# Token transposes of a transformer layer with experts: from TensorE to DMA transposes on SP's queue

**Profile.** How to read it: one execution, slowest core, us unless ns; L and a number is a source line. 1 busy time by engine, 2 the same in 40 slices (tenths; PEclk the granted TensorE clock), 3 DMA queues, 4 the chain that set the end, 5 groups by cost and what they waited for, 6 DMA issues and landing times.

```text
span 3962.3 us, 61377 instructions; the slowest of 8 cores (3944.7 to 3962.3 us)
## 1 busy us (share of the span) xinstructions
PE 3640.9 (92%) x23602; PEld 2170.6 (55%) x23602; DVE 1175.3 (30%) x2180; ACT 1141.7 (29%) x2355; POOL 802.9 (20%) x766
## 2 busy tenths in 40 slices
PE   5676788999989999999999999999999998889987
PEld 2232344444556676767666666767676644444443
DVE  3222455653211111111111111111111007760786
ACT  1121232223312222222222222222222335553454
POOL 0000011110012112121212122121212004540554
PEclk9787899999999999999999999999999999999998
DMA  9999999980241716226161251614311407870776
GB/s 185 153 167 162 153 173 171 121 130 19 70 141 49 245 49 213 81 69 224 57 236 52 96 194 65 229 59 170 123 54 53 151 16 253 264 249 1 232 247 217
DMA packets 166363, 554.24 MB, mean 140 GB/s; under 512 B 41792, under 2 KB 42048, under 8 KB 161472
## 3 DMA queue, kind: packets, MB, share of 16 engines
q0 software_dynamic: 94560, 322.74, 35.6%
q1 hardware_dynamic: 71520, 227.57, 17.1%
HBM read 978.94 MB, written 204.47 MB: 299 GB/s over the span
## 4 chain that ended last, share of the span: by engine, by line
PE 68%; DMA 19%; DVE 8%; issue 3%; POOL 1%; ACT 1%; another core or an unknown queue 1%; DVEq 0%; SPq 0%; POOLq 0%; ACTq 0%
PE pb L644 24%; PE pb L627 24%; DMA xa<-x 11%; DMA r<-y_scr,pos_i 4%; PE pb L528 4%; PE pb L548 4%; PE pb L561 4%; PE pb L602 3%; DVE oldf L1094 3%; DVE r L1094 2%; DVE asc L945 2%; PE pb L616 2%; DMA gw_sb<-gw 1%; PE pb L473 1%; DMA xn_scr<-spare 1%
## 5 line engine op out<-in xcount | busy, mean ns | idle before, releaser
L644 PE MATMUL pb<-r 128*128 128x512 bf16 x4544 | 993.8, 379 | 0.0
L858 ACT ACTIVATE r<-pb,b1g 128x256 bf16<-128x256 f32 x1136 | 477.3, 470 | 1569.3 <-PE pb L627 1569.3
L644 PEld LDWEIGHTS pb<-r 128*128 128x128 bf16 x4544 | 442.0, 98 | 520.6 <-issue 2.2
L627 PE MATMUL pb<-oldf,r 128*128 128x256 bf16 x4608 | 511.4, 273 | 0.0
L627 PE MATMUL pb<-xa,r 128*128 128x256 bf16 x4480 | 494.8, 273 | 0.0
L602 PE MATMUL pb<-r,attnT 128*128 128x512 bf16 x2048 | 466.8, 386 | 18.9 <-ACT attnT L802 18.9
L627 PEld LDWEIGHTS pb<-oldf,r 128*128 128x128 bf16 x4608 | 450.2, 98 | 59.5
L561 PE MATMUL pb<-r 128*128 128x512 bf16 x2048 | 470.4, 389 | 2.6 <-ACT r L779 2.6
L627 PEld LDWEIGHTS pb<-xa,r 128*128 128x128 bf16 x4480 | 438.4, 98 | 58.2
L257 POOL DMA_INDIRECT r<-w2s,widx x71 | 70.5, 993 | 1680.5 <-ACT r L858 1433.0
L602 PEld LDWEIGHTS pb<-r,attnT 128*128 128x128 bf16 x2048 | 200.4, 99 | 260.7 <-issue 40.2
(11 more groups left out here) (150 smaller groups left out, 2626.0 us busy)
## 6 DMA issues: line engine op xcount, KB each, us to landing
y_scr<-r SPq DMA_DIRECT2D x142, 512.0 KB, 2.8
xa<-x SPq DMA_DIRECT2D x128, 512.0 KB, 7.2
w1s<-w POOLq DMA_DIRECT2D x64, 512.0 KB, 23.6
w2s<-w POOLq DMA_DIRECT2D x64, 512.0 KB, 22.5
out<-xa SPq DMA_DIRECT2D x64, 512.0 KB, 5.1
s_scr<-s_sb SPq DMA_DIRECT2D x32, 256.0 KB, 11.8
s_sb<-s_scr SPq DMA_DIRECT2D x32, 256.0 KB
xn_scr<-xntm SPq DMA_DIRECT2D x31, 256.0 KB, 19.9
```

The lines of the kernel that those rows point to most:

```text
L627: o = t.matmul(pb[hd % 4 // 2][:, (hd % 2) * UT:(hd % 2 + 1) * UT], W1[j % 2][:, hc * DH + hd * 128:hc * DH + (hd + 1) * 128], xT[j % 2][: ...
L644: o = t.matmul(pb[4 + 2 * ti + half][:, :], hbuf[:, hd, ti * 128:(ti + 1) * 128], W2[j % 2][:, hd * H + half * 512:hd * H + (half + 1) * 512],
L858: s.activation(hbuf[:, hd, :], pb[hd % 4 // 2][:, (hd % 2) * UT:(hd % 2 + 1) * UT], AF.Relu, bias=b1g[:, j % 2, hd:hd + 1]).then_inc(a_h, 1)
```

**Old kernel.**

| | before |
|---|---|
| median of 3 runs | 3982.83 us (3977.84 to 4001.19) |
| profiled execution, its own time | 3963.9 us |
| span of the slowest core in it | 3962.3 us (the 8 cores: 3944.7 to 3962.3) |
| TensorE matmuls busy | 3640.9 us, 92% of the span |
| VectorE, ScalarE, GpSimd busy | 30%, 29%, 20% |
| chain that ended last, by engine | PE 68%, DMA 19%, DVE 8%, issue 3% |
| chain by line, the two largest | output layer (L644) 24%, hidden layer (L627) 24% |
| SP's hardware queue (q1) | 71520 packets, 227.57 MB, 17.1% of 16 engines |
| GpSimd's software queue (q0) | 94560 packets, 322.74 MB, 35.6% of 16 engines |
| issue to landing, store of 512 KB of expert rows | 2.8 us (median) |
| issue to landing, store of 256 KB of xn | 19.9 us (median) |

**Computes.**

```python
# x: 32 x 2048 x 1024, f32; per core 4 batches
xn = layernorm(x)
y = (xn @ W_qkv.T).reshape(32, 2048, 1024, 3)            # q, k, v = y[..., 0], y[..., 1], y[..., 2]
s = softmax(q @ k.T / 32) @ v @ W_out.T                  # one head, over 2048 tokens
gates = softmax(xn @ gate_W)                             # 8 experts, the 2 best of each token
cw = the two best gates, divided by their sum
f = xn + sum_e cw[:, e] * (relu(xn @ W1[e] + b1[e]) @ W2[e] + b2[e])   # 1024 -> 2048 -> 1024
out = x + s * silu(f)
```

**Patch.** The rows of a unit are no longer turned by TensorE. SP issues two DMA transposes for each unit, from the gathered rows in SBUF to `xT`, after the stores of the rows of two units before; TensorE waits for their arrival ahead of hidden(j). The tokens of batches 2 and 3 come by four DMA transposes of 512 tokens for each batch, straight from `xn_scr` in memory: batch 2 once the last unit but one is through its output layer, batch 3 once all units are. The loads into staging tiles, the transposes on TensorE, and the copies on VectorE and ScalarE that belonged to them are gone.

```diff
@@ GpSimd: gather of a unit's tokens
-                        g.wait_ge(t_ft, n - 3)
+                        g.wait_ge(d_xt[j % 2], 32 * (j // 2))
                     gather(xg[n % 4], xn_d, idx_sb[:, n:n + 1], d_xg[n % 4])
@@ SP
-            for n in range(NST - 4):
-                store_y(n)
+            def unit_features(j):
+                if j == 0:
+                    q.wait_ge(v_d, D_ALL)
+                elif j == 1:
+                    q.wait_ge(v_id, 2)
+                else:
+                    q.wait_ge(t_m1, HIDC * (j - 1))
+                for ti in range(2):
+                    n = 2 * j + ti
+                    q.wait_ge(d_xg[n % 4], 16 * (n // 4 + 1))
+                    q.dma_start_transpose(xT[j % 2][:, :, ti * 128:(ti + 1) * 128],
+                                          xg[n % 4]).then_inc(d_xt[j % 2], 16)
+
+            def batch_features(b):
+                for k in range(4):
+                    q.dma_start_transpose(xf[b][:, :, k * 512:(k + 1) * 512],
+                                          xn_d[b * S + k * 512:b * S + (k + 1) * 512, :]).then_inc(d_xf[k], 16)
+
+            unit_features(0)
+            unit_features(1)
+            for j in range(NU - 2):
+                store_y(2 * j)
+                store_y(2 * j + 1)
+                unit_features(j + 2)
 
             q.wait_ge(t_m1, HIDC * (NU - 1))
-            q.wait_ge(t_ft, NST)
-            (loads of batch 2's tokens into four staging tiles)
             q.wait_ge(d_mn, 16)
             q.dma_start(out=R[0][:, 0:8192], in_=mn_d[:, 0:8192]).then_inc(d_m, 16)
             q.dma_start(out=R[0][:, 8192:16384], in_=mn_d[:, 8192:16384]).then_inc(d_n, 16)
-            for n in range(NST - 4, NST):
-                store_y(n)
+            store_y(NST - 4)
+            store_y(NST - 3)
+            q.wait_ge(t_m2, 4 * (NU - 1))
+            batch_features(2)
+            store_y(NST - 2)
+            store_y(NST - 1)
...
+            for k in range(4):
+                q.wait_ge(d_y[k], 16 * Y_STORES[k])
+            q.wait_ge(t_m2, 4 * NU)
+            batch_features(3)
@@ TensorE
             def hidden(j, hd):
                 if hd == 0:
-                    t.wait_ge(v_ft, 2 * j + 2)
+                    if j == 0:
+                        t.wait_ge(a_ex, 8 * QT)
+                    t.wait_ge(d_xt[j % 2], 32 * (j // 2 + 1))
                     t.wait_ge(d_w1[j % 2], 16 * (j // 2 + 1))
@@ queries(b, n), each fourth of a batch
-                    elif b == 3:
-                        t.wait_ge(a_lt, 2 * QT)
+                    else:
+                        t.wait_ge(d_xf[tq], 16 * (b - 1))
@@
-                else:
-                    unit_transposes(0)
                 context(1, qt, 0)
@@
             for j in range(NU):
                 for hd in range(HIDC):
                     hidden(j, hd)
-                    if j == NU - 1:
-                        ...
-                        to_features(2 + hd % 2, stage[hd])
-                if j < NU - 1:
-                    unit_transposes(j + 1)
                 for ti in range(2):
                     for half in range(2):
                         output(j, ti, half)
@@ batch 2's attention
-                    if b == 2:
-                        t.wait_ge(d_x3[qt % 2], 16 * (qt // 2 + 1))
-                        t.wait_ge(a_at, 2 * (b * QT + qt) + 1)
-                        to_features(4, xntm[:, qt % 2, :])
```

More of the change, by code:

```diff
@@ L119, in build_program @@
               xa[:, 0, :].bitcast(BF16).rearrange("p (hc t) -> p hc t", hc=HC)]
[L121 to L125, removed]
         nh = R[0][:, 8192:16384].bitcast(F32).rearrange("p (n h) -> p n h", n=4)
@@ L165, in build_program @@
         d_x = sems("d_x", 4)
-        d_xs, d_ss, d_sl, d_x3 = sems("d_xs", 7), sems("d_ss", 2), sems("d_sl", 2), sems("d_x3", 2)
+        d_xs, d_ss, d_sl, d_xf = sems("d_xs", 7), sems("d_ss", 2), sems("d_sl", 2), sems("d_xf", 4)
         d_mn, d_m, d_n = sem("d_mn"), sem("d_m"), sem("d_n")
@@ L169, in build_program @@
         d_w1, d_w2, d_b1, d_b2 = sems("d_w1", 2), sems("d_w2", 2), sems("d_b1", 2), sems("d_b2", 2)
-        d_st = sems("d_st", 4)
+        d_xt = sems("d_xt", 2)
         d_yao, d_ybo, d_yaw, d_ybw = (sem(n) for n in ("d_yao", "d_ybo", "d_yaw", "d_ybw"))
@@ L175, in build_program @@
         t_s, t_tr, t_c, t_dp = (sem(n) for n in ("t_s", "t_tr", "t_c", "t_dp"))
-        t_ft, t_m1, t_m2, t_oh = sem("t_ft"), sem("t_m1"), sem("t_m2"), sem("t_oh")
+        t_m1, t_m2, t_oh = sem("t_m1"), sem("t_m2"), sem("t_oh")
         a_ln, a_rs, a_mf, a_q, a_v = (sem(n) for n in ("a_ln", "a_rs", "a_mf", "a_q", "a_v"))
-        a_ex, a_at, a_de, a_h, a_lt = (sem(n) for n in ("a_ex", "a_at", "a_de", "a_h", "a_lt"))
+        a_ex, a_at, a_de, a_h = (sem(n) for n in ("a_ex", "a_at", "a_de", "a_h"))
         a_fo, a_fw, a_to, a_tw = (sem(n) for n in ("a_fo", "a_fw", "a_to", "a_tw"))
@@ L184, in build_program @@
         v_oh, v_id = sem("v_oh"), sem("v_id")
-        v_ft, v_y, v_co, v_cw = sem("v_ft"), sem("v_y"), sem("v_co"), sem("v_cw")
+        v_y, v_co, v_cw = sem("v_y"), sem("v_co"), sem("v_cw")
         Y_STORES = [len(range(s, NST, 4)) for s in range(4)]
@@ L358, in load_x @@
                     if c < 4:
-                        q.wait_ge(a_lt, QT)
+                        q.wait_ge(t_m1, HIDC * (NU - 1))
                     else:
@@ L395, in sp @@
                 store_s(1, qt)
-            for n in range(NST - 4):
-                store_y(n)
-            q.wait_ge(t_m1, HIDC * (NU - 1))
-            q.wait_ge(t_ft, NST)
[L402 to L408, removed]
+            def unit_features(j):
[20 more added lines that the diff above has]
+                unit_features(j + 2)
+            q.wait_ge(t_m1, HIDC * (NU - 1))
             q.wait_ge(d_mn, 16)
@@ L418, in load_s @@
                 q.dma_start(out=s_sb[:, i % 2, :], in_=s_d[i * 128:(i + 1) * 128, :]).then_inc(d_sl[i % 2], 16)
[L420 to L427, removed]
             for n in range(4):
@@ L431, in sp @@
                 load_s(i)
-                load_x3(i)
+            for k in range(4):
+                q.wait_ge(d_y[k], 16 * Y_STORES[k])
+            q.wait_ge(t_m2, 4 * NU)
+            batch_features(3)
             for i in range(2 * QT):
@@ L436, in sp @@
                     load_x(NT + 2 * i + 3)
-                if i < QT - 2:
-                    load_x3(i + 2)
                 sl = (2 * i) % 4
@@ L515, in queries @@
                         t.wait_ge(a_h, HIDC * NU)
-                        t.wait_ge(a_lt, QT)
                         t.wait_ge(d_m, 16)
@@ L578, in attn_transposes @@
                     t.wait_ge(v_y, 4 * NU)
[L579 to L582, removed]
                 for part in range(2):
@@ L605, in context, with hidden @@
                 o.then_inc(t_c, 1)
-            def unit_transposes(j):
-                for ti in range(2):
-                    n = 2 * j + ti
+            def hidden(j, hd):
+                if hd == 0:
                     if j == 0:
                         t.wait_ge(a_ex, 8 * QT)
-                    else:
[L613 to L621, removed]
-                    t.wait_ge(v_ft, 2 * j + 2)
+                    t.wait_ge(d_xt[j % 2], 32 * (j // 2 + 1))
                     t.wait_ge(d_w1[j % 2], 16 * (j // 2 + 1))
@@ L859, in act @@
                                  AF.Relu, bias=b1g[:, j % 2, hd:hd + 1]).then_inc(a_h, 1)
[L860 to L864, removed]
             s.preload_act_table_set("exp_and_others")
@@ L887, in act @@
                     s.activation(own_yA, ownf, AF.Tanh, scale=0.5).then_inc(a_tw, 1)
[L888 to L894, removed]
                     if i < 2 * QT - 1:
@@ L1068, in one_hot @@
                                 ALU.is_equal, ALU.mult).then_inc(v_oh, 1)
[L1070 to L1078, removed]
             def expert_rows(j):
@@ L1128, in dve @@
                     row_max(1, qt + 1, (0, 1, 2, 3))
-                else:
-                    evict_unit(0)
                 store_context(1, qt, 0)
@@ L1133, in dve @@
             for j in range(NU):
-                if j < NU - 1:
-                    evict_unit(j + 1)
                 expert_rows(j)
```

**Predicted.** The prediction took TensorE to set the pace in the expert stage; 63 + 5 + 10 = 78 us won, with 10 us of waiting allowed, gave 3915 us against 3982.83 before, 8 times in 10 between 3880 and 3985 us.

**Outcome.** The kernel now needs 4.5% more time.

The kernel with DMA transposes took 4188.99 us (median of 5 runs) against 3982.83 us before. So counted, the kernel took 4144.91 to 4188.99 us (median 4164): 1.045 times as long as before, 95% interval 1.0379 to 1.0521. The profiled execution took 4175.35 us, and its slowest core, core 4, has a span of 4173.8 us; the eight cores lie between 4002.9 and 4173.8 us, where before they lay within 18 us of each other.

What follows compares the result with a forecast made beforehand.

Steps and rivals of the forecast that it cites:

- the 78 us that were to be won: Whole kernel: 63 us from the steady loop, 5 us at the units' start, 10 us in the last unit.
- even four times that fits: Expert units: a 512 KB pair of DMA transposes, even at four times a 2.8 us row store, fits in 27.8 us.
- a mean DMA share of 0.35 in the stage: Expert stage: the DMA engines average 0.35 busy while the pairs of transposes are in flight.
- The units' gain, 0.90 us each: Steady loop of expert units: 70 units each lose 0.90 us of token transposes on TensorE, 63 us won.
- the 10 us allowed for the last unit: After the units: 10 us of waiting for the DMA transposes of the third batch's 4 MB (batch 2).
- the start of the units: First units: output matmuls cover most of a 15.99 us gather, first transposes newly cost 5 to 8 us; about 5 us net won.
- The last unit: Last expert unit: 16 groups of eight transposes leave TensorE, 0.61 us each, 9.8 us won.
- Batches 2 and 3: nothing won: Third batch's attention: nothing won, since 284 us with transposes compares with 296 us without them in the fourth.
- The stated way to the other side: Expert units: slow DMA transposes, 2.2 us wait in each of 70 units, 154 us lost, about 4060 us; over 1% slower: 0.15.

**Why the prediction was wrong.**

The forecast was 3915 us, faster; measured was 4188.99 us (about 4164 us over the executions that the ratio counts), slower by 4.5%.

**The main cause.** At the seven changes of expert the two DMA transposes of a unit (a pair) stand in the 16 DMA engines together with the gathers of the new expert's weights, 4 MB each in rows of 32 KB, and move at a crawl: up to 85 us for a pair that takes 2.7 us alone. TensorE waits for the transposes: 272.3 us in the profile's slowest core, 27.7 us of them for the first unit's pair. With the hidden weights merely asked for after the transposes had landed, the kernel took 3978.98 us, so the order alone gives back 4164 - 3979 = 185 us. With no weights gathered after the first two units it took 3914.24 us, 250 us less; that also leaves out the waits for the weights themselves. Either is more than the 78 us that were to be won, and mild collisions are enough: on core 2, where no pair took over 31 us, the seven changes still cost 95 us.

**The step that failed.** The prediction allowed a pair 27.8 us, took from a 512 KB row store (2.8 us) that "even four times that fits", and leaned on a mean DMA share of 0.35 in the stage. Alone, the pair was even faster than that. But the share is a mean of quiet units and seven short bursts, which the kernel before already shows (windows of core 0, a quiet stretch and a change of expert; the last two numbers are DMA share and GB/s):

```profile
1140.00:1285.00 145.00, 145.00 (x1049) 99.14 (x1048) 20.27 (x31) 33.56 (x80) 30.68 (x32) 1.00 0.17 55
1290.00:1365.00 75.00, 75.00 (x556) 52.84 (x555) 9.49 (x14) 18.52 (x45) 11.85 (x12) 1.00 0.87 290
```

A cost taken from a quiet row was applied to the burst, where it did not hold. Nor were the 27.8 us there: at a change the rows land late, and on cores 4 to 7 the pair starts 11 to 18 us into them. While the weights run at full rate, what decides is not bytes: beside 32 KB packets one group of 16 small packets passed in 1.30 us, about the 1.41 us of one weight packet; with rows of 8 KB one group in 0.37 us, a weight packet's 0.37 us.

The Trainium skill, page "DMA: Bandwidth & Descriptors", section "Queues, rings and completion order", says that each DMA engine takes turns between its queues a whole packet at a time. By that rule a small packet waits out a large one at each turn, and the traces agree, with the 1.30 and 0.37 us above.

**The order that set it up.** The first two units of an expert both load its weights, one for each set of weight buffers. The rows of the second are gathered behind 4 MB of output weights and directly ahead of 4 MB of hidden weights, and the transposes go out when the rows have landed, which is when the hidden weights start to flow. TensorE's own transposes read the rows in SBUF and met nobody: before, on core 0, they waited for gathered rows twice, 15.1 and 1.6 us, and the hidden layers never waited for weights.

**The units' gain, 0.90 us each, was right.** The period went from 28.68 to 27.79 us. That the kernel without the later weights took 3914.24 us, close to the 3915 us forecast, is luck in part: the 10 us allowed for the last unit (next point) were not needed, and the start of the units came out 16 us worse than forecast.

**The last unit was right.** Its transposes on TensorE were to give back 10 us; 10.3 us was measured. The 10 us allowed for waiting there were not needed: by its packet records batch 2's 4 MB take 16.8 us on core 4, with no weights in flight. With this half of the change alone the kernel measured 0.9979 of the time before (0.9951 to 1.0008).

**The start of the units was mis-sized.** The forecast was 5 us won: the first pair at 5 to 8 us, against a hidden gather wait. The gather's part came true (first period 46.3 to 29.7 us, 16.6 us won), but the first pair was issued into two weight gathers, and the first hidden layer started 28.0 us after the attention: 11 us lost. No run moved those two gathers, so that they are the cause is not shown here.

**Batches 2 and 3: nothing won, as forecast.** 809.0 us before, 808.2 us after.

**The stated way to the other side missed the form.** It had all 70 units wait 2.2 us each, on pairs of 30 us. In fact some 60 units waited for nothing, and single changes of expert cost up to 73 us.

**What stays open.** 21 of 56 collided pairs drag on for 46 to 85 us, while the weights too slow down (83 GB/s in such a stall, against 323 GB/s in a mild one). With 8 KB rows none of 28 pairs took over 39 us, so the size of the packets seems to have a part in it; how the two queues come to hold each other up was not tried. How much a core loses differs from run to run: core 2 took 3991 to 4150 us in four executions.

**What to carry to other kernels.**

A mean DMA share says nothing about the moment at which a new transfer will be in flight: look for bursts in the slices, and ask what is issued just before and after it. The DMA transposes here went in packets of 256 B and were held up, a pair by up to 82 us, where they met gathers of long rows at full rate. Order such transposes ahead of the gather by a wait, and then check that the delayed gather still makes its own deadline (here that wait took the time from 4164 back to 3979 us, no better than before; without the later weights it was 3914 us).

**What the runs showed of the hardware.**

- A DMA transpose of 128 x 1024 bf16 from SBUF to SBUF runs as 1024 packets of 256 B; two of them take 2.7 us alone, 512 KB / 2.7 us = 194 GB/s. From memory, batch 2's 4 MB take 16.8 to 18.9 us on the eight cores, 222 to 250 GB/s. The Trainium skill, page "DMA: Bandwidth & Descriptors", section "Latency and other measured facts", gives 261 GB/s for a DMA transpose with a middle dimension that isn't contiguous, and 350 to 400 GB/s for the contiguous case. The transfers from memory lie 4 to 15% below the first figure and far below the second; no run here varies the layout.
- The Trainium skill, page "DMA: Bandwidth & Descriptors", section "Rules for kernel authors", says, in a row on transposes that corrupt each other, that a transpose next to ordinary DMAs needs nothing. In time it was not free here: 2.7 us became up to 85 us.
- The issuing queue is held as well: 44.13 us at two transposes that take 2.63 us to issue in a quiet unit; the row stores behind them left late.
- After such an idle stretch TensorE starts at the lower of its two levels: the granted clock was 0.54 in the 72 us stall (1.2 GHz for most of it, where 2.4 is full speed) and 0.82 over the next hidden layer, which took 16.86 us instead of 13.97 (chain of waits of core 4):

```profile
2256.34 16.86 PE pb L616 x128
...
2287.01 13.97 PE pb L616 x128
```
